# One layer of gated cross attention and ternary FFN: the context turned by DMA and joined late in each batch, and output products between the gate products of the last three tiles

## The chip, the cores and the metric

The kernel runs on one core of one Trainium2 chip. The metric is the device time of a run in microseconds (us). The kernel before takes 1268.2 us, the median of 3 runs (1267.87 to 1273.37).

## The reference, cut to what matters

```python
# x (32, 100, 512), ctx (32, 361, 512), mask (32, 361): 16 heads of 32 columns, 64 features each
q = heads(layernorm(x) @ Wq.T + bq)
k, v = heads(ctx @ Wk.T + bk), heads(ctx @ Wv.T + bv)
q1, k1 = relu(q @ Wqf.T), relu(k @ Wkf.T) * mask
kv = einsum('bhnf,bhne->bhfe', k1, v)
attn = einsum('bhmf,bhfe->bhme', q1, kv) / (q1 @ k1.sum(n) + 1e-8)
x = x + tanh(g_xattn) * (merge(attn) @ Wo.T + bo)
h = layernorm(x); h = h * rsqrt(mean(h * h) + eps) * w_norm
value, gate = split(act_quant(h) @ weight_quant(w_gv).T)       # 512 -> 2 x 2048
u = value * silu(gate)
x = x + tanh(g_ffn) * (layernorm(x) + act_quant(u) @ weight_quant(w_out).T)
# weight_quant: round(w / mean|w|) clipped to -1..1; act_quant: 127 levels of each row's largest magnitude
```

## The kernel before, in words

**Two stages.** The attention goes over 32 batches b, in 8 groups g of four (r = 0 to 3); the FFN goes over 25 tiles of 128 of the 3200 rows. Each engine has its own instruction list, written out by hand in the order in which it runs, with semaphores between the engines. SP issues nearly all DMAs from one queue, in its written order.

**A batch of the attention.** Its context (361 rows of 512) lies in SBUF as three tiles of 128, 128 and 105 rows. `transpose_ctx` (lines 1333 to 1344) turns each with four PE matmuls against an identity into a PSUM bank, so that the 512 columns stand on the partitions. From that bank ACT's `hi_ctx` (685 to 693) writes the context rounded to fp32r, and DVE's `lo_ctx` (941 to 947) the rest, bank minus hi. The large products are sums of three matmuls (`split_matmul`, 1260 to 1266), hi with hi (line 1263), with lo (1264), and lo with hi (1265). A batch's PE order in a group's later batches (r > 0) is:

```python
keys(g, r, m)                          # m = 0 to 3: 12 matmuls each, on 361 columns
transpose_ctx(g, mode, r + 1, 0); transpose_ctx(g, mode, r + 1, 1)
mapped_keys(g, r, (0, 1)); kv(b - 1); mapped_keys(g, r, (2,))
attend(b - 1, (r - 1) % GB)
values(g, r, 0); transpose_ctx(g, mode, r + 1, 2); values(g, r, 1); values(g, r, 2)
```

`mapped_keys` is the feature product of tiles 0 and 1, then 2, from ACT's copy of the keys (kT, line 796); ACT and DVE take half of each bank through Relu into `kmap` (ACT line 712, DVE line 999). `kv` (96 matmuls, line 1367) and `attend` (32, line 1382) are those of the batch before. ACT copies the denominators out (`denominators`, line 721); DVE takes their reciprocals and multiplies (`attn_rows`). DVE adds masked bias to the values (`vones`, line 1155); POOL makes that bias (line 595) and the columns of ones behind it. In a group's first batch the normalised x of four batches is turned on PE between the key products, and the query products and their feature maps follow the values.

**The banks.** A ring of two PSUM banks (`T_RING`) holds the turned x and context, a ring of four (`M_RING`) keys, mapped keys, values and queries; two more hold kv and attention. `t_take` and `m_take` let PE wait until the bank's previous user is read.

**The weights of the FFN** are made ternary beside the attention, 48 chunks of 128 x 1024. Groups 0 and 1 ("sum") load all of them, three a batch, for the sum of magnitudes. From group 2 on ("gv", "out", "last") one chunk a batch is loaded, rounded on DVE, cast by ACT to `ternb` (line 739), turned by two transposing DMAs into `w_tile` and stored to scratch DRAM (`store_w`, lines 423 to 442). For SP a batch is `load_w`, `load_ctx` (two batches ahead), `store_attn`, `store_w`, and a wait for that store.

**A tile of the FFN.** `project(t)` is the product with Wo; norm and quantisation of the row follow on DVE, POOL and ACT; `turn_h` turns it by DMA. `gate_value(t, j)` is a fourth of the gate and value products, in a ring of two bank pairs: ACT's `silu`, DVE's `products` (u, line 1067). `u_scale` finds the row's scale (us, line 1086), POOL's `round_u` (653 to 661) rounds u in two halves (line 660), ACT's `u_bf16` (774 to 780) casts them, each after the preceding tile's turn has landed, and SP's `turn_u` (538 to 545) turns each half by DMA. `down(t)` (line 1560) is the output product, 16 matmuls, and `out_row` adds the base. For the last three tiles PE has (lines 1569 to 1572):

```python
for t in range(NTILE - 3, NTILE):
    gate_values(t)
for t in range(NTILE - 4, NTILE):
    down(t)
```

and ACT runs the four `silu` of a tile ahead of the two `u_bf16` of the tile before (lines 902 to 908).

## Time and profile before

| | |
|---|---|
| median of 3 runs | 1268.2 us |
| profiled execution | 1267.5 us |
| its span on the core | 1265.8 us |
| PE busy (matmuls) | 1236.0 us, 98%, 12580 instructions |
| PE weight loads | 977.0 us, 77% |
| DVE busy | 760.4 us, 60% |
| ACT busy | 550.6 us, 44% |
| POOL busy | 251.8 us, 20% |
| DMA, mean | 98 GB/s |
| granted TensorE clock | full in all 40 slices |

PE is TensorE's matmul part, PEld its weight loads, DVE VectorE, ACT ScalarE, POOL GpSimd, SP the engine that issues the DMAs. A row of the trace names engine, line, operation and out<-in; what stands in brackets is idle time ahead of an instruction and what ended it. Times in the rows run from the start of the span.

### The profile page before, as it was taken

To read this page: it belongs to the slowest core of one execution; us is meant where nothing else is said; L and a number is where in the kernel's file an instruction comes from. 1 tells how busy PE (TensorE), PEld (TensorE's weight loads), DVE (VectorE), ACT (ScalarE), POOL (GpSimd) and SP (SyncE) were. 2 spreads that over 40 slices of the span, in tenths; PEclk is the share of its full clock that TensorE was granted. 3 is DMA by queue.
4 is the path that set the end of the run, shared out by engine and by line. 5 is a ranking of instruction groups with operands and counts; after the bars stand their busy time and mean duration, and the time that the engine had idled before them with its cause. 6 is when DMAs were issued, how large, how long until landed. Compare 5 with 4: busy or idle time off the path is not lost.

```text
span 1265.8 us, 29193 instructions
## 1 busy us (share of the span) xinstructions
PE 1236.0 (98%) x12580; PEld 977.0 (77%) x12580; DVE 760.4 (60%) x1327; ACT 550.6 (44%) x958; POOL 251.8 (20%) x208
## 2 busy tenths in 40 slices
PE   7999999999999999999999999999998999999987
PEld 6898989989888898998889899888854555555543
DVE  5255526645653663565357346535689888888874
ACT  4445454443434344343433434444354455454542
POOL 1011102000110110010011001001224344443431
PEclk9999999999999999999999999999999999999999
DMA  6234414332222333222333322252445444344423
GB/s 184 90 118 144 128 48 143 95 91 65 65 81 76 89 101 90 64 66 75 80 79 109 95 58 72 73 173 57 129 148 118 119 103 124 95 113 116 105 50 84
DMA packets 181034, 123.80 MB, mean 98 GB/s; under 512 B 121826, under 2 KB 146954, under 8 KB 180778
## 3 DMA queue, kind: packets, MB, share of 16 engines
q1 hardware_dynamic: 180682, 121.87, 35.1%
q8 instruction: 100, 1.64, 0.5%
q14 instruction: 28, 0.23, 0.1%
q10 hardware_dynamic: 224, 0.07, 0.0%
HBM read 79.83 MB, written 19.40 MB: 78 GB/s over the span
## 4 chain that ended last, share of the span: by engine, by line
PE 91%; DVE 5%; DMA 1%; issue 1%; POOL 1%; ACT 1%; SPq 0%; ACTq 0%; DVEq 0%
PE m_banks L1263 16%; PE m_banks L1265 15%; PE m_banks L1264 15%; PE m_banks L1523 7%; PE bank L1367 7%; PE m_banks L1409 7%; PE bank L1560 5%; PE bank L1523 3%; PE bank L1342 3%; PE m_banks L1496 2%; PE bank L1382 2%; PE bank L1263 1%; PE bank L1265 1%; PE bank L1264 1%; DVE u L1067 1%
## 5 line engine op out<-in xcount | busy, mean ns | idle before, releaser
L796 ACT ACTIVATE kT_qT<-m_banks,bias_col 128x361 f32<-128x361 f32 x128 | 71.8, 564 | 239.0 <-PE m_banks L1265 239.0
L1263 PE MATMUL m_banks<-ctxT_hi,wkT_hi 128*128 128x362 f32 x512 | 172.0, 336 | 0.3 <-issue 0.3
L1155 DVE SCALAR_TENSOR_TENSOR vones<-m_banks,maskT,bv_masked 128x512 f32<-128x512 f32 (+1 forms) x96 | 72.0, 750 | 163.7 <-PE m_banks L1265 162.0
L1264 PE MATMUL m_banks<-ctxT_lo,wkT_hi 128*128 128x362 f32 x512 | 168.2, 329 | 0.0
L1265 PE MATMUL m_banks<-ctxT_hi,wkT_lo 128*128 128x362 f32 x512 | 167.8, 328 | 0.0
L946 DVE TENSOR_TENSOR ctxT_lo<-bank,ctxT_hi 128x512 fp32r<-128x512 f32 (+1 forms) x95 | 62.8, 661 | 171.7 <-ACT ctxT_hi L691 171.5
L1263 PE MATMUL m_banks<-wvT_hi,ctxT_hi 128*128 128x512 f32 (+1 forms) x384 | 157.8, 411 | 0.0
L595 POOL TENSOR_TENSOR bv_masked<-bv_bc,maskT 128x1536 f32<-128x1536 f32 x32 | 89.8, 2808 | 330.3 <-DVE vones L1155 325.1
L1265 PE MATMUL m_banks<-wvT_hi,ctxT_lo 128*128 128x512 f32 (+1 forms) x384 | 151.2, 394 | 0.0
L1264 PE MATMUL m_banks<-wvT_lo,ctxT_hi 128*128 128x512 f32 (+1 forms) x384 | 150.8, 393 | 0.0
L1523 PE MATMUL m_banks<-wgvT,hT 128*128 128x512 bf16 x560 | 128.7, 379 | 9.8 <-DVE u L1067 9.7
L1523 PEld LDWEIGHTS m_banks<-wgvT,hT 128*128 128x128 bf16 x560 | 53.9, 98 | 77.4 <-DVE u L1067 13.2
L999 DVE TENSOR_SCALAR kmap<-m_banks 128x512 f32<-128x512 f32 (+1 forms) x96 | 63.4, 688 | 77.3 <-PE m_banks L1409 76.9
L1263 PEld LDWEIGHTS m_banks<-ctxT_hi,wkT_hi 128*128 128x128 f32 x512 | 96.3, 188 | 6.6 <-issue 5.5
L1264 PEld LDWEIGHTS m_banks<-ctxT_lo,wkT_hi 128*128 128x128 f32 x512 | 96.9, 189 | 0.7
L1265 PEld LDWEIGHTS m_banks<-ctxT_hi,wkT_lo 128*128 128x128 f32 x512 | 96.6, 189 | 0.0
L1367 PE MATMUL bank<-vones,kmap 128*64 128x33 f32 (+1 forms) x3072 | 95.8, 223 | 0.4 <-DVE vones L1155 0.4
L1409 PE MATMUL m_banks<-fmap_k,kT_qT 32*128 32x64 f32 (+1 forms) x3072 | 95.4, 268 | 0.8 <-DVE kmap L999 0.8
L1560 PE MATMUL bank<-woutT,uT 128*128 128x512 bf16 x400 | 90.5, 380 | 4.6 <-DMA uT<-uq 3.1
L1367 PEld LDWEIGHTS bank<-vones,kmap 128*64 128x64 f32 (+1 forms) x3072 | 92.2, 138 | 3.0 <-issue 0.9
L599 POOL COPY vones<-maskT 128x48 f32<-128x48 f32 x32 | 8.8, 275 | 426.7 <-PE bank L1367 426.7
L1409 PEld LDWEIGHTS m_banks<-fmap_k,kT_qT 32*128 32x128 f32 (+1 forms) x3072 | 86.6, 180 | 7.8 <-ACT kT_qT L796 5.0
(148 smaller groups left out, 2197.3 us busy)
## 6 DMA issues: line engine op xcount, KB each, us to landing
w_stage<-in_L_ffn_w_gv SPq DMA_DIRECT2D x32, 512.0 KB, 4.0
ctx_nat<-in_ctx SPq DMA_DIRECT2D x31, 512.0 KB, 5.0
w_stage<-in_L_ffn_w_out SPq DMA_DIRECT2D x16, 512.0 KB, 4.3
ctx_nat<-in_ctx SPq DMA_DIRECT2D x32, 210.0 KB, 5.3
attn_scratch<-attn_sb SPq DMA_DIRECT2D x32, 200.0 KB, 3.9
attn_in<-attn_scratch SPq DMA_DIRECT2D x25, 256.0 KB, 3.1
x_in<-in_x SPq DMA_DIRECT2D x25, 256.0 KB, 3.5
out_dram<-o_sb SPq DMA_DIRECT2D x25, 256.0 KB, 2.3
```

The lines of the kernel that those rows point to most:

```text
L595: pool.tensor_tensor(bv_masked[:], bv_bc[:].rearrange("p (o h) -> p o h", o=1).to_broadcast((P, NT, H)), mask_of(b, H), ALU.mult).then_inc ...
L796: nc.scalar.activation(kT[:, c, :], m_bank(("kt", r, c))[:, 0:SK], ACT.Identity, bias=bias_col[:, 1, c:c + 1]).then_inc(kt_ok, 1)
L946: nc.vector.tensor_tensor(lo, t_bank(mode, ("ctx", r, j))[:].rearrange("p (c t) -> p c t", c=KC)[:, :, 0:n], hi.bitcast(F32), ALU.subtract ...
L999: nc.vector.tensor_scalar(kmap_half(b, j, 1), kmap_banks(j, 1), 0.0, None, ALU.max).then_inc(kmap_upper, 1)
L1155: nc.vector.scalar_tensor_tensor(value_columns(j, n), m_bank(("v", r, j))[0:n, :].rearrange("p (h e) -> p h e", e=HD), maskT[0:n, j, b:b + ...
L1263: nc.tensor.matmul(out_, lh, rh, start=(k == 0), stop=False)
L1264: nc.tensor.matmul(out_, lh, rl, start=False, stop=False)
L1265: last = nc.tensor.matmul(out_, ll, rh, start=False, stop=(k == len(steps) - 1))
L1367: last = nc.tensor.matmul(kv_bank(b)[q * FD:(q + 1) * FD, p * HV:(p + 1) * HV], kmap[0:n, kmap_tile(b, j), f0:f0 + FD], vones[0:n, j, h * ...
L1409: last = nc.tensor.matmul(dst[k][0:n, cols], kT[rows, c, t0:t0 + n], fmap_k[rows, :], start=True, stop=True)
L1523: last = nc.tensor.matmul(gv_pair(n)[w][:], hT[:, t % 2, c, :], wgvT[j // 2][:, c, 2 * w + j % 2, :], start=(c == 0), stop=(c == KC - 1))
L1560: last = nc.tensor.matmul(out_bank(t)[:], uT[:, t % 2, k, :], woutT[:, k, :], start=(k == 0), stop=(k == HC - 1))
```

## The change

**Attention.** For b = 1 to 31 the PE transposes go. A transposing DMA (`turn_ctx`) reads 368 rows of the context straight from DRAM as 16-bit halves, 1024 columns, and puts them on the partitions, so that even partitions hold a number's low half and odd ones its high half. Four DMAs from SBUF to SBUF (`part_planes`) part even and odd partitions into a plane of low and one of high halves. POOL (`lower_halves`) and ACT (`upper_halves`) write the two planes into the 16-bit halves of `ctx_bits`, which lies in kmap's tiles 0 and 1. `hi_ctx` and `lo_ctx` then make hi and lo in one instruction each, from SBUF. Batch 0 keeps the PE transposes.

```diff
+            turned_ctx = flat_nat[:, 0:2 * KC * SKX].rearrange("p (k t) -> p k t", t=SKX)
+            planes = flat_nat[:, NT * H * 2:NT * H * 2 + 2 * KC * SKX].rearrange("p (w k t) -> p w k t", w=2, t=SKX)
+            ctx_bits = kmap[:].rearrange("p t f -> p (t f)")[:, 0:KC * SKX].rearrange("p (k t) -> p k t", t=SKX)
+            halves = ctx_bits.bitcast(U16).rearrange("p k (t w) -> p k t w", w=2)
...
+                    def turn_ctx(b):
+
+                        if b >= 2:
+                            sp.wait_ge(planes_ld, (b - 1) * 64)
+                        row = min(b * SK, B * SK - SKX)
+                        sp.dma_start(turned_ctx, ctx_rows[row:row + SKX, :], transpose=True).then_inc(ctx_turned, 16)
+
+                    def part_planes(b):
+
+                        sp.wait_ge(ctx_turned, b * 16)
+                        if b == 1:
+                            sp.wait_ge(ctx_t, NT)
+                        else:
+                            sp.wait_ge(upper_ok, b - 1)
+                            sp.wait_ge(lower_ok, b - 1)
+                        skip = b * SK - min(b * SK, B * SK - SKX)
+                        for w in range(2):
+                            for i in range(2):
+                                sp.dma_start(planes[i * P // 2:(i + 1) * P // 2, w, :, 0:SK],
+                                             turned_ctx[w:P:2, i:2 * KC:2, skip:skip + SK]).then_inc(planes_ld, 16)
...
+                        if 0 < b < B - 1:
+                            lower_halves(b + 1)
...
+                    def lower_halves(n):
+
+                        pool.wait_ge(planes_ld, n * 64)
+                        if n >= 2:
+                            pool.wait_ge(ctx_lo, NT + n - 1)
+                        pool.tensor_copy(halves[:, :, 0:SK, 0], planes[:, 0, :, 0:SK]).then_inc(lower_ok, 1)
...
+                    def upper_halves(n):
+
+                        act.wait_ge(planes_ld, n * 64)
+                        if n >= 2:
+                            act.wait_ge(ctx_lo, NT + n - 1)
+                        nc.scalar.activation(halves[:, :, 0:SK, 1], planes[:, 1, :, 0:SK], ACT.Copy).then_inc(upper_ok, 1)
+
+                    def hi_ctx(n):
+
+                        act.wait_ge(upper_ok, n)
+                        act.wait_ge(lower_ok, n)
+                        if n >= 2:
+                            act.wait_ge(v_mm, (n - 1) * NT)
+                        nc.scalar.activation(ctxT[n % 2][0][:, :, 0:SK], ctx_bits[:, :, 0:SK], ACT.Copy).then_inc(ctx_hi, 1)
...
+                    def lo_ctx(n):
+
+                        dve.wait_ge(ctx_hi, NT + n)
+                        hi, lo = (t[:, :, 0:SK] for t in ctxT[n % 2])
+                        nc.vector.tensor_tensor(lo, ctx_bits[:, :, 0:SK], hi.bitcast(F32), ALU.subtract).then_inc(ctx_lo, 1)
```

ACT and DVE do this late in the batch before:

```diff
-                                if turns:
-                                    hi_ctx(g, mode, r + 1, 0)
+                                kv_copy(b - 1)
                                 for j in range(NT - 1):
                                     kmap_lower_out(b, j)
-                                if turns:
-                                    hi_ctx(g, mode, r + 1, 1)
-                                kv_copy(b - 1)
-                                kmap_lower_out(b, NT - 1)
                                 denominators(b - 1)
                                 if g == WO_GROUP:
                                     setup_weight("o", r, LATER_DONE + r)
+                                if turns:
+                                    upper_halves(b + 1)
+                                kmap_lower_out(b, NT - 1)
+                                if turns:
+                                    hi_ctx(b + 1)
                                 if mode == "sum":
-                                    magnitudes(g, r, range(SUM_PER_SLOT - 1))
+                                    magnitudes(g, r, range(SUM_PER_SLOT))
                                 else:
                                     ternary_bf16(g, r)
-                                if turns:
-                                    hi_ctx(g, mode, r + 1, 2)
-                                if mode == "sum":
-                                    magnitudes(g, r, range(SUM_PER_SLOT - 1, SUM_PER_SLOT))
...
-                                        lo_ctx(g, mode, r + 1, j - 1)
-                                elif j == 1:
-                                    if g == WO_GROUP:
...
-                                    if turns and t < 0:
-                                        lo_ctx(g, mode, r + 1, 2)
+                                elif j == 0 and g == WO_GROUP:
...
-                                    lo_ctx(g, mode, r + 1, 2)
-                                if t == 0 and j == 0:
-                                    lo_ctx(g, mode, r + 1, 2)
+                                    lo_ctx(1)
+                                if not opening and j == 0:
+                                    dve.wait_ge(kmap_mm, 2 * b + 2)
+                                    kmap_upper_out(b, NT - 1)
+                                    if turns and t < 0:
+                                        lo_ctx(b + 1)
```

kmap's tiles move by one and stand in one buffer; so `kv` comes ahead of the mapped keys, and tile 2's mapped keys go behind the first value product. Values take the ring of two banks, the turned x that of four.

```diff
+            T_RING = []
+            for r in range(GB):
+                T_RING += [("wo", r, 0)] + [("v", r, j) for j in range(NT)]
...
             for r in range(GB):
-                M_RING += [("kt", r, c) for c in range(KC)] + [("kmap", r, i) for i in range(2 * HPC)]
-                M_RING += [("wo", r, 0)] + [("v", r, j) for j in range(NT)]
+                for c in range(KC):
+                    M_RING += ([("x", 0, c)] if r == 0 else []) + [("kt", r, c)]
+                M_RING += [("kmap", r, i) for i in range(2 * HPC)]
...
             def kmap_tile(b, j):
 
-                return 2 * NT - 2 if j == NT - 1 else b % 2 * 2 + j
+                return NT - 1 + j
...
                                 pe.wait_ge(wq_ld, 16)
-                            elif turns:
-                                transpose_ctx(g, mode, r + 1, 0)
-                                transpose_ctx(g, mode, r + 1, 1)
+                                pe.wait_ge(setup_lo, WV_DONE)
+                                pe.wait_ge(x_lo, 3)
                             else:
-                                project(1)
-                            if not opening:
+                                if b == B - 1:
+                                    t_take(g, ("wo", r, 0))
+                                    project(1)
+                                kv(b - 1)
                                 pe.wait_ge(kt_ok, (b + 1) * KC)
                                 mapped_keys(g, r, (0, 1))
-                                kv(b - 1)
-                                mapped_keys(g, r, (2,))
-                            if r == 1:
-                                pe.wait_ge(qmap_ok, (g + 1) * NP)
-                            if opening:
-                                pe.wait_ge(setup_lo, WV_DONE)
-                            else:
+                                if r == 1:
+                                    pe.wait_ge(qmap_ok, (g + 1) * NP)
                                 attend(b - 1, (r - 1) % GB)
...
                             for j in range(NT):
+                                if opening and j == 1:
+                                    pe.wait_ge(x_lo, 4)
                                 values(g, r, j)
                                 if opening:
                                     for m in range(j, j + 1 + j // 2):
                                         setup_weight("q", m, WV_DONE + m)
-                                    transpose_ctx(g, mode, r + 1, j)
-                                elif j == 0 and turns:
-                                    transpose_ctx(g, mode, r + 1, 2)
-                            if g == SUM_GROUPS and r == 0:
-                                pe.wait_ge(wstat_step, 2)
+                                elif j == 0:
+                                    if g == SUM_GROUPS and r == 0:
+                                        pe.wait_ge(wstat_step, 2)
+                                    mapped_keys(g, r, (2,))
```

On SP the turned weight chunk is stored a batch later, and the group's order is new. DVE's row statistics and normalisation of the next group's x go to the start of batches r = 2 and r = 3.

```diff
                         for r in range(GB):
+                            b = g * GB + r
+                            if b + 1 < B:
+                                part_planes(b + 1)
+                            if b > SUM_GROUPS * GB:
+                                store_w(b - SUM_GROUPS * GB - 1)
                             if r == 1 and mode != "last":
                                 load_x(g + 1)
                             load_w(g, mode, r)
-                            if r < 2:
-                                load_ctx(g, r + 2)
-                            elif mode != "last":
-                                load_ctx(g + 1, r - 2)
-                            b = g * GB + r
...
                             if b >= 2:
                                 store_attn(b - 2)
+                            if b + 2 < B:
+                                turn_ctx(b + 2)
                             if b == B - 1:
                                 load_gate_value(1)
                             if mode != "sum":
-                                store_w(g, mode, r)
-
-                                sp.wait_ge(w_st, ((g - SUM_GROUPS) * GB + r + 1) * 16)
+                                turn_w(b - SUM_GROUPS * GB)
```

**The last three tiles.** PE's gate products and output products alternate. ACT casts u of a tile ahead of the next tile's silu. In the last tile each j has a maximum of its own, and DVE rounds and casts the first half of u (`last_first_half`), POOL and ACT the second; SP turns each half after its signal.

```diff
                     for t in range(NTILE - 3, NTILE):
                         gate_values(t)
-                    for t in range(NTILE - 4, NTILE):
-                        down(t)
+                        down(t - 1)
+                    down(NTILE - 1)
...
                     for t in range(NTILE - 2, NTILE):
+                        u_bf16(t - 1, 0)
+                        u_bf16(t - 1, 1)
                         for j in range(JB):
                             silu(t, j)
-                        u_bf16(t - 1, 0)
-                        u_bf16(t - 1, 1)
-                    u_bf16(NTILE - 1, 0)
                     u_bf16(NTILE - 1, 1)
...
-                        if j % 2:
+                        if t == NTILE - 1:
+                            dve.wait_ge(u_ok, n + 1)
+                            nc.vector.tensor_reduce(um[:, j:j + 1], u[:, cols], AX_X, ALU.max, apply_absolute_value=True
+                                                    ).then_inc(um_step, 1)
+                        elif j % 2:
...
-                            sp.wait_ge(uq_ok, t * 2 + w + 1)
+                            if t < NTILE - 1:
+                                sp.wait_ge(uq_ok, t * 2 + w + 1)
+                            elif w == 0:
+                                sp.wait_ge(last_half, 2)
+                            else:
+                                sp.wait_ge(uq_ok, t * 2 + w)
...
-                    turn_u(NTILE - 3)
-                    turn_u(NTILE - 2)
-                    store_tile(NTILE - 4)
-                    turn_u(NTILE - 1)
                     for t in range(NTILE - 3, NTILE):
-                        store_tile(t)
+                        turn_u(t)
+                        store_tile(t - 1)
+                    store_tile(NTILE - 1)
...
+                        for w in range(1 if t == NTILE - 1 else 0, 2):
                             half = slice(w * HID // 2, (w + 1) * HID // 2)
...
+                    def last_first_half():
+
+                        half = slice(0, HID // 2)
+                        dve.wait_ge(us_ok, NTILE)
+                        dve.wait_ge(uq_ok, 2 * NTILE - 2)
+                        nc.vector.tensor_scalar(uround[:, half], u[:, half], us[:, 3:4], ROUND, ALU.mult, ALU.add
+                                                ).then_inc(last_half, 1)
+                        dve.wait_ge(last_half, 1)
+                        dve.wait_ge(uT_ld[NTILE % 2], turned(NTILE - 2, 2))
+                        nc.vector.tensor_scalar(uq[:, half], uround[:, half], -ROUND, None, ALU.add).then_inc(last_half, 1)
...
+                    out_row(NTILE - 4)
                     for t in range(NTILE - 2, NTILE):
                         for j in range(JB):
                             products(t, j)
                         u_scale(t)
-                    for t in range(NTILE - 4, NTILE):
-                        out_row(t)
+                        if t == NTILE - 1:
+                            last_first_half()
+                        out_row(t - 1)
+                    out_row(NTILE - 1)
```

## Rows read from the trace of the kernel before

**Rows 1.** Part 4 of the page: the chain that ended last, by line.
```profile
PE m_banks L1263 16%; PE m_banks L1265 15%; PE m_banks L1264 15%; PE m_banks L1523 7%; PE bank L1367 7%; PE m_banks L1409 7%; PE bank L1560 5%; PE bank L1523 3%; PE bank L1342 3%; PE m_banks L1496 2%; PE bank L1382 2%; PE bank L1263 1%; PE bank L1265 1%; PE bank L1264 1%; DVE u L1067 1%
```

**Rows 2.** Timeline of PE: start us, us, engine, line, op, out<-in, xcount [idle before].
```profile
646.40 1.03 PE L1342 MATMUL bank<-ident,ctx_nat 128*128 128x128 f32 x8
647.37 2.01 PE L1409 MATMUL m_banks<-fmap_k,kT_qT 32*128 32x64 f32 x64
649.31 2.99 PE L1367 MATMUL bank<-vones,kmap 128*64 128x33 f32 x96
...
653.13 0.92 PE L1382 MATMUL bank<-qmap,kv_sb 64*64 64x100 f32 x32
653.98 0.50 PE L1263 MATMUL m_banks<-wvT_hi,ctxT_hi 128*128 128x512 f32 x1
...
656.88 0.52 PE L1342 MATMUL bank<-ident,ctx_nat 105*128 105x105 f32 x4
657.17 0.48 PE L1263 MATMUL m_banks<-wvT_hi,ctxT_hi 128*128 128x512 f32 x1
657.49 0.39 PE L1264 MATMUL m_banks<-wvT_lo,ctxT_hi 128*128 128x512 f32 x1
...
670.83 1.03 PE L1342 MATMUL bank<-ident,ctx_nat 128*128 128x128 f32 x8
```

**Rows 3.** Stretches: us, busy (x) of PE PEld DVE ACT POOL, PEclk, DMA, GB/s.
```profile
638.43:662.85 24.42, 24.42 (x321) 22.02 (x320) 15.39 (x26) 9.19 (x17) 3.94 (x3) 1.00 0.31 77
1217.66:1265.80 48.14, 35.58 (x161) 15.15 (x160) 25.52 (x51) 14.93 (x20) 7.37 (x7) 0.99 0.28 66
```

**Rows 4.** Stretches, line 1342 alone: us, PE (x) PEld (x), PEclk, DMA, GB/s.
```profile
60.00:900.00 840.00, 46.76 (x360) 41.82 (x360) 1.00 0.32 91
```

**Rows 5.** Groups by line: busy us, mean ns of one, idle before and releaser.
```profile
L780 ACT ACTIVATE uq<-uround 128x1024 bf16<-128x1024 f32 x50 | 52.4, 1055 | 40.1 <-POOL uround L660 33.8 <-DMA uT<-uq 5.5
...
L946 DVE TENSOR_TENSOR ctxT_lo<-bank,ctxT_hi 128x512 fp32r<-128x512 f32 (+1 forms) x95 | 62.8, 661 | 171.7 <-ACT ctxT_hi L691 171.5
...
L660 POOL TENSOR_SCALAR uround<-u,us 128x1024 f32<-128x1024 f32 x50 | 55.5, 1123 | 159.5 <-DVE us L1086 159.5
...
L595 POOL TENSOR_TENSOR bv_masked<-bv_bc,maskT 128x1536 f32<-128x1536 f32 x32 | 89.8, 2808 | 330.3 <-DVE vones L1155 325.1
```

**Rows 6.** Timeline of ACT, the denominators of that batch.
```profile
654.12 2.02 ACT L721 ACTIVATE recip<-bank 32x400 f32<-32x400 f32 x4 [0.25 <-PE bank L1382]
```

**Rows 7.** DMA issues: KB each where listed, median us to landing.
```profile
ctx_nat<-in_ctx SPq DMA_DIRECT2D x32, 210.0 KB, 5.3
...
uT<-uq SPq DMA_TRANSPOSE x50, 3.2
...
w_tile<-ternb SPq DMA_TRANSPOSE x48, 2.5
```

**Rows 8.** Timeline of SP's queue: start us, us until issued.
```profile
657.25 2.54 SPq L430 DMA_TRANSPOSE w_tile<-ternb  x2
```

**Rows 9.** Waits of PE: releaser, total us, count, longest.
```profile
PE m_banks L1523 <- DVE u L1067: 9.7, 6, 2.3
```

**Rows 10.** Timelines of POOL and ACT in the last three tiles.
```profile
1231.46 2.22 POOL L660 TENSOR_SCALAR uround<-u,us 128x1024 f32<-128x1024 f32 x2 [10.86 <-DVE us L1086]
...
1248.91 2.22 POOL L660 TENSOR_SCALAR uround<-u,us 128x1024 f32<-128x1024 f32 x2 [6.51 <-DVE us L1086]
...
1253.29 2.00 ACT L780 ACTIVATE uq<-uround 128x1024 bf16<-128x1024 f32 x2 [5.46 <-DMA uT<-uq]
```

**Rows 11.** Stretch at the very end, columns as in rows 3.
```profile
1264.00:1265.80 1.80, 0.00 (x0) 0.00 (x0) 0.00 (x0) 0.00 (x0) 0.00 (x0) 0.71 0.39 146
```

**Rows 12.** Timelines of DVE and POOL, the rounding of h.
```profile
1214.67 1.59 DVE L1058 TENSOR_SCALAR hround<-h,hs 128x512 f32<-128x512 f32 x1
1214.69 1.29 POOL L623 TENSOR_TENSOR xb<-x_in,bo_bc 128x512 f32<-128x512 f32 x1
...
1225.39 0.49 DVE L1058 TENSOR_SCALAR hround<-h,hs 128x512 f32<-128x512 f32 x1
```

## Prediction of the time

> **What bounds the kernel now.** I read the chain of waits first, since shares of busy time average unlike stages: the entries of its list by line are PE's all but the last, the key and value products (lines 1263 to 1265) in front, and PE's line 1342, the turning of ctx_2048, has 3% [rows 1]. Then PE through one middle batch: from one group of eight transposes (646.40) to the next (670.83) are 24.43 us, and no row has idle time in brackets [rows 2]. The stages say the same: from 638.43, where that batch's key products begin, to 662.85 PE is busy 24.42 of 24.42 us at full clock, DVE 15.39, ACT 9.19, POOL 3.94; from 1217.66 on, however, PE is busy only 35.58 of 48.14 [rows 3]. So through the attention PE's own instructions are the time, and one removed there is won if nothing else comes late; at the end a chain of small dependent steps decides.
>
> **The transposes that go.** In a batch the eight for tiles 0 and 1 hold PE from 646.40 to 647.37, 0.97 us; the four for tile 2 from 656.88 to 657.17, 0.29; and the matmul behind these lasts until 657.49, 0.32, where twelve value products take 653.98 to 656.88, 0.24 each: 0.97 + 0.29 + 0.08 = 1.34 us [rows 2]. 360 of them lie in 60 to 900 us [rows 4], 12 in each of the batches b = 1 to 30: 30 x 1.34 = 40.2 us. The chain's share, 3% of 1265.8 us for all 384, gives 0.099 each, 35.6 for 360 and 38 with the 0.08s [rows 1]: the lower end. The upper end is 43: the new order changes the kind of operand once less a batch, for at most 0.1. The period becomes 23.1 us.
>
> **What takes their place,** on a clock with t = 0 at a batch's first key product. PE by the lengths of rows 2: keys to 8.0, kv to 10.9, mapped keys 0 and 1 to 12.8, attend to 13.7, values 0 to 16.5, mapped keys 2 to 17.4, values 1 and 2 to 23.1. The next batch's context must have left DVE (ctx_lo) by then.
> ACT now passes over 1444 elements twice (upper halves, hi) where it made one pass from PSUM in three pieces. 1024 from SBUF take 1055 ns [rows 5], so 1444 take 1.5 us. The denominators end 2.2 us after attend, as now (653.98 and 656.14) [rows 2, 6]: 15.9. Upper halves then end at 17.4, the Relu of tile 2 at 18.1, hi at 19.6. DVE's lo is at most today's three pieces of 661 ns [rows 5], 2.0 us: 21.6. **The slack is 1.5 us** in all but a group's first batch, which has its query products besides. No row shows a 16-bit pass with a strided write: it may cost as the 32-bit one, 1.5, or a multiple; I take 1.5, the same engine and count, and keep 4.5, three passes, for the range. Below 3.0 nothing is late.
> POOL's join lies between 1.6 us (1024 in 1123 ns) and 2.6 (1536 in 2808) [rows 5]; it stands behind the masked bias (t = 0.9 to 3.7) and is needed by 18.
> DMA: 128 KB turned land 2.5 us after issue, 256 KB after 3.2, so a context's 736 KB after about 2.5 + 608/128 x 0.7 = 5.8 us [rows 7]. That is from SBUF and the new source is DRAM; at the bytes per us of the slowest context load, 210 KB in 5.3, it would be 18.6 [rows 7], which I keep as the far end. The four parting DMAs of 180 KB are issued some 0.5 apart and land, at that load's 5.3, by 6.8.
> SP: part_planes of the next batch stands behind turn_w, which waits for ACT's ternb: at t = 20.7 behind hi, plus 2.5 for its two transposes [rows 8], t = 0.1 of the next batch. The planes land at 7 and are needed at 15.9. turn_ctx follows store_attn and the planes (t = 7), lands near 13 and is needed 10 us later; what it holds back, turn_w, waits for ACT anyway. In the "sum" batches the third load_w holds SP until the first magnitude, t = 21; turn_ctx then lands 6 us into the next batch, behind a 512 KB load, and the planes at 13, three early. With 18.6 us of turning these seven batches would each wait about 5.5, 38 in all.
> At nothing: kv, now ahead of the mapped keys, needs its bank from attn_rows, which DVE leaves 3 us before; the last kT copy (ACT to 8.7) is covered by kv's 2.9; values on two banks, as values 2 need tile 0's copy, done three us before; store_w a batch later, kmap in one buffer, the moved statistics. If the cover of kT went, 0.7 a batch.
> **Opening:** 12 transposes less (-1.3), but values 0 now wait for the third piece of xT_lo, which comes about as much later: 0, within 1.
>
> **The last three tiles.** PE has 35.6 us of work from 1217.66 on [rows 3] and waits for DVE's u up to 2.3 us at a time [rows 9]. The new order puts an output product of 3.5 between the gate products, yet ACT now casts u of the old tile ahead of the new tile's silu, where the silu came first. Tile 22's rounding ends at 1233.68 [rows 10]; its second cast (1.06) ends at 1234.8, and the first silu (0.7, an estimate) now starts behind it: each of the last two tiles falls back about 1.7 us, so the scales that POOL takes up at 1248.91 [rows 10] come near 1252.2, and one gate product waits 3 us. Against that the last cast no longer waits 5.46 us for the preceding turn: it ended at 1255.29 [rows 10]; now it ends 1.1 + 1.1 behind 1252.2, and with DVE doing the first half the two turns issue from 1253.9, 1.27 each [rows 8], the second landing at 1258.4 [rows 7], within 0.5 of where it does now. At full clock the tail gives 0. But the work ahead ends at 1217.66 + 32.1 + 3 = 1252.8, so PE stands idle 5.6 us. After its last matmul, with nothing more to do, the granted clock falls: mean 0.71 over 1264.0 to 1265.8 [rows 11], while all waits of up to 2.3 us kept it at 1.00. I take the last product at the lower level, 1.2 GHz: +3.5 (from -2 to +7, if the 3 us wait lowers it too).
> DVE's rounding of 512 elements takes 0.49 us alone and 1.59 while POOL works [rows 12]. The Trainium skill (SBUF — State Buffer, "SBUF: two separate sides") has VectorE, in its two-port modes or with two SBUF inputs, and GpSimd hold one port pair in turn, the loser blocked for a whole instruction; these rows agree. By that rule the last tile's two halves, started on DVE and POOL by the same signal, would lose up to 1.1 us to each other (1232 in all), and lo, which had one PSUM input and now has two from SBUF, could be held by POOL's join, were that 12 us later than on my clock.
>
> **The sum.** The profiled execution took 1267.5 us (span 1265.8 and 1.7 around it), 0.7 under the median of 1268.2. 1267.5 - 40.2 + 0 + 3.5 = 1230.8: **1231 us**.
>
> **Rivals.**
> (a) The join is late in part. For: 1.5 us of slack and a 16-bit pass in no row. Against: an ACT pass that moves as many elements as the 32-bit one should cost as much. Every us above 3.0 costs one in each of the 23 batches not followed by query products: at 4.5, 1231 + 34 = 1265; at 4.0, 1254.
> (b) The DMA chain replaces PE as the bound, and the kernel is slower. Turning waits for the planes and the planes for turning: from t = 7, turning plus 6.8 must end by 23.1 + 15.9, so it decides from 25 us for a context, 30 GB/s, and eats the whole gain at 27. For: a DRAM source read in 16-bit columns is in no row. Against: 128 KB for 0.7 us more is 187 GB/s [rows 7]. At 35 us every batch waits 10: 1231 + 30 x 10 = 1531.
> (c) The end does gain: if the casts don't hold silu back, PE loses its 9 us of waits but for the last turn and the clock stays: 1222. Against: ACT's written order.
> (d) No change: seven "sum" batches at 18.6 us of turning take 38 back, 1268.
>
> **How the numbers follow.** The forecast, with 1222 to 1236 as its own range, 0.66; (a) 0.14, from 1236 to 1265; (c) 0.05; (d) 0.05; (b) 0.10. Faster by over 0.5%, about what a measurement of this kernel can tell from no change: 0.85; within it 0.05; slower 0.10. The range takes in the forecast, (c) and half of (a), 1221 to 1250.
>
> **What would show it.** Right: line 1342 with 24 matmuls, a period of 23.1 us with PE busy throughout, lo ending near 21.6, planes landed by t = 7, a turn in about 6 us. Wrong: PE idle ahead of the first key product, released by lo. If ACT's pass is then above 3 us it is (a); if ACT itself waits for planes, (b) or (d). In the tail: a wait near 3 us, one near 5.6, and the last 16 matmuls at 0.43 us each; at 0.22 the clock term is wrong.

## The result, and the profile after

The changed kernel takes 1269.0 us (median of 20 runs, 1261.6 to 1271.7) beside 1273.4 for the kernel before, now in 20 runs (1267.9 to 1280.1): the ratio is 0.9955, 95% interval 0.9941 to 0.9968, some 5.7 us less. 1231 was forecast, with a range of 1221 to 1250: faster, but by a seventh of the expected. The trace of the kernel before on which the forecast stands was one of its fastest executions; a second one is among the experiments. One correction to the description ahead of the prediction: the weights of the FFN are 24 chunks, not 48; each is loaded twice, which makes 48 loads.

The page of the changed kernel: span, busy time, granted clock and DMA share in 40 slices, packets and queues.

```profile
span 1266.1 us, 28567 instructions
...
PE 1219.1 (96%) x12208; PEld 946.2 (75%) x12208; DVE 734.3 (58%) x1269; ACT 594.4 (47%) x926; POOL 307.0 (24%) x238
...
PEclk9999899989999999999999999999999999999998
DMA  9188565566687557576657848594554354443413
...
DMA packets 294863, 147.12 MB, mean 116 GB/s; under 512 B 215105, under 2 KB 271977, under 8 KB 294610
...
q1 hardware_dynamic: 294514, 145.24, 58.9%
q8 instruction: 97, 1.59, 0.6%
```

PE has 372 matmuls fewer, but is busy only 16.9 us less, and the clock is below full in two slices of the first fourth. The data queue q1 goes from 35.1% to 58.9% of the DMA engines' time. From the timeline of PE I took the start of each batch's first key product; a batch's period goes from one to the next. The table has their sums for every trace of this study, the variants of the experiments included (us; "1 to 8" are the periods of batches 1 to 8, "from 31" goes to the end of the span):

| kernel | to batch 1 | 1 to 8 | 9 to 30 | from 31 | span |
|---|---|---|---|---|---|
| before, the execution of the rows | 54.4 | 224.9 | 609.3 | 377.1 | 1265.8 |
| before, a second execution | 56.8 | 224.8 | 609.5 | 378.6 | 1269.7 |
| changed | 57.2 | 239.3 | 589.5 | 380.1 | 1266.1 |
| changed, old end | 57.5 | 235.9 | 588.1 | 377.0 | 1258.5 |
| changed, light loads | 60.5 | 228.8 | 589.2 | 380.2 | 1258.6 |
| before, copies early | 56.1 | 246.4 | 609.4 | 376.8 | 1288.6 |
| before, copies late | 55.8 | 230.8 | 609.9 | 378.4 | 1274.8 |
| changed, long runs | 60.9 | 226.3 | 586.2 | 378.9 | 1252.2 |
| changed, turn gated | 61.1 | 222.6 | 588.8 | 381.6 | 1254.1 |
| long runs, old end | 57.6 | 225.6 | 586.4 | 378.6 | 1248.1 |
| long runs, gated, old end | 58.3 | 222.6 | 586.1 | 378.6 | 1245.6 |
| long runs, gated, two silu first | 59.2 | 222.2 | 586.1 | 378.7 | 1246.3 |
| long runs, gated, old end, four banks | 58.5 | 220.4 | 585.9 | 379.7 | 1244.5 |
| the same, x late | 57.6 | 220.1 | 593.5 | 379.9 | 1251.2 |

Against the trace of before, the changed kernel wins 19.9 us in batches 9 to 30, loses 14.4 in batches 1 to 8, 2.8 ahead of them and 3.0 behind: +0.3.

So the loss has a place, batches 1 to 8. Batches 0 to 7 load three weight chunks each; batch 8 loads one, but batch 7's last load (250.35) holds the planes that go out in it back to 258.46. PE's timeline in batch 4, columns as in rows 2:

```profile
141.88 2.99 PE L1436 MATMUL bank<-vones,kmap 128*64 128x33 f32 x96
144.80 1.77 PE L1478 MATMUL m_banks<-fmap_k,kT_qT 32*128 32x64 f32 x50
148.87 1.12 PE L1478 MATMUL m_banks<-fmap_k,kT_qT 32*128 32x64 f32 x14 [2.30 <-issue]
149.92 1.61 PE L1451 MATMUL bank<-qmap,kv_sb 64*64 64x100 f32 x32
...
152.23 0.77 PE L1340 MATMUL bank<-wvT_hi,ctxT_hi 128*128 128x512 f32 x1
```

PE stops behind the 50th of 64 mapped-key matmuls, where the code has no wait, and goes on 2.30 us later; the releaser is "issue", that is, nothing that the profile shows. Below, a "stop" is such an idle time of PE without a releaser. The same trace in stretches, columns as in rows 3 (the DMA share is the packets' time over that of 16 engines and can pass 1):

```profile
142.20:146.60 4.40, 4.37 (x142) 4.19 (x138) 0.55 (x1) 1.00 (x3) 0.15 (x1) 1.00 1.13 154
146.60:148.90 2.30, 0.03 (x4) 0.03 (x4) 0.00 (x0) 0.00 (x0) 1.82 (x2) 0.79 0.73 272
148.90:154.60 5.70, 5.70 (x56) 4.86 (x57) 1.62 (x3) 4.03 (x8) 0.00 (x0) 0.50 0.02 7
154.60:160.00 5.40, 5.40 (x52) 4.27 (x51) 2.49 (x4) 3.99 (x4) 0.00 (x0) 0.99 0.01 3
```

Ahead of the stop the DMA share is 1.13: the planes' four DMAs (issued from 137.5) and two loads of 512 KB (from 140.2) are in the queue. Behind it the granted clock is 0.50, 1.2 GHz, for 5.7 us: a value product takes 0.43 us, not 0.23. Batches 6 and 8 look alike (stops of 3.31 and 3.16 us, ending at 217.05 and 271.12). The three batches are 6.4, 5.1 and 5.3 us longer than before, where 1.1 less each was normal: 20 us for three stops of 8.8 us together, the slow clock behind them, and in batch 4 also waits of 1.07 us for ctx_lo and 1.7 for xT_lo.

What PE lacks there, by the DMA view, are its own instructions. DMA carries them too: the queue q8, "instruction", has 97 packets and 1.59 MB, 65 bytes for each of PE's 2 x 12208 matmuls and weight loads, 16.4 KB a packet. That this queue is PE's is worked out from counts, not read, but the counts leave little room: with the entries in which PE only waits, the fourteen traces have 255.8 to 256.1 entries of PE a packet. The DMA view of 140.0 to 147.9, the 7.9 us up to the restart:

```profile
q1 hardware_dynamic: 1183, 1.38, 111.6%
q8 instruction: 1, 0.02, 0.9%
```

One packet of instructions in 7.9 us, in the very stretch in which PE takes most of them: kv, the mapped keys and attend are 192 small matmuls, each with its weight load, in 5.9 us, which by 65 bytes each is 25 KB, one and a half packets. The narrowest window that holds that packet, 146.5 to 146.6:

```profile
q8 instruction: 1, 0.02, 69.3%
```

It begins as PE stops (146.57). In the stops of batches 6 and 8 the packet begins 0.8 and 0.4 us behind the beginning of the stop (214.5 for 213.74, 268.3 for 267.96), and PE goes on 2.3 to 2.8 us behind the packet's beginning in all three. That is the rule in this study: of the 48 stops of 0.25 us or more from batch 1 on, in all fourteen traces, 47 end 2.2 to 3.6 us behind the beginning of a packet of q8, whether they last 0.3 us or 4.0; one ends 5.0 us behind it. The Trainium skill (Runtime: NRT & Kernel Launch, "Instruction fetch mechanics") says that each engine streams its instructions in blocks of 16 KiB over a DMA queue of its own while it executes, and that the cost of a new block is mostly hidden. The size agrees; that it is hidden holds in most of batches 9 to 30, and not here.

### The profile page after: what moved, and what is told of

Its sections match the earlier page's. It is cut to its first block, busy times and chain, and to the rows that moved or that the text cites. A ratio compares the mean times of both kernels' runs of the same rounds, so it can differ in the third digit from the quotient of the medians.

```text
span 1266.1 us, 28567 instructions
## 1 busy us (share of the span) xinstructions
PE 1219.1 (96%) x12208; PEld 946.2 (75%) x12208; DVE 734.3 (58%) x1269; ACT 594.4 (47%) x926; POOL 307.0 (24%) x238
## 3 DMA queue, kind: packets, MB, share of 16 engines
q1 hardware_dynamic: 294514, 145.24, 58.9%
q8 instruction: 97, 1.59, 0.6%
## 4 chain that ended last, share of the span: by engine, by line
PE 83%; DVE 6%; DMA 5%; issue 2%; ACT 2%; POOL 1%; SPq 1%; ACTq 0%; DVEq 0%
PE bank L1340 9%; PE m_banks L1340 8%; PE bank L1341 8%; PE bank L1342 8%; PE m_banks L1341 8%; PE m_banks L1342 8%; PE m_banks L1589 7%; PE bank L1436 7%; PE m_banks L1478 7%; PE bank L1626 5%; PE bank L1589 3%; DMA ctx_nat<-in_ctx 2%; PE bank L1451 2%; PE m_banks L1561 2%; DMA w_stage<-in_L_ffn_w_gv 1%
## 5 line engine op out<-in xcount | busy, mean ns | idle before, releaser
L1340 PE MATMUL bank<-wvT_hi,ctxT_hi 128*128 128x512 f32 (+1 forms) x384 | 160.7, 418 | 1.2 <-DVE xT_lo L1038 1.0
L1341 PE MATMUL bank<-wvT_lo,ctxT_hi 128*128 128x512 f32 (+1 forms) x384 | 153.3, 399 | 3.3 <-issue 3.3
L1342 PE MATMUL bank<-wvT_hi,ctxT_lo 128*128 128x512 f32 (+1 forms) x384 | 153.3, 399 | 0.0
L1217 DVE SCALAR_TENSOR_TENSOR vones<-bank,maskT,bv_masked 128x512 f32<-128x512 f32 (+1 forms) x96 | 71.5, 747 | 82.2 <-PE bank L1342 79.4
L643 POOL COPY kmap<-ctx_nat 128x1444 uint16<-128x1444 uint16 x31 | 56.7, 1829 | 235.7 <-DMA ctx_nat<-ctx_nat 235.7
L1340 PEld LDWEIGHTS m_banks<-ctxT_hi,wkT_hi 128*128 128x128 f32 x512 | 96.9, 189 | 10.8 <-issue 5.6
L706 POOL TENSOR_SCALAR uround<-u,us 128x1024 f32<-128x1024 f32 x49 | 54.8, 1130 | 162.9 <-DVE us L1151 162.9
## 6 DMA issues: line engine op xcount, KB each, us to landing
ctx_nat<-ctx_nat SPq DMA_DIRECT2D x124, 180.5 KB, 6.1
```

Source lines behind the costliest of these rows:

```text
L643: pool.tensor_copy(halves[:, :, 0:SK, 0], planes[:, 0, :, 0:SK]).then_inc(lower_ok, 1)
L1217: nc.vector.scalar_tensor_tensor(value_columns(j, n), t_bank(("v", r, j))[0:n, :].rearrange("p (h e) -> p h e", e=HD), maskT[0:n, j, b:b + ...
L1340: nc.tensor.matmul(out_, lh, rh, start=(k == 0), stop=False)
L1341: nc.tensor.matmul(out_, lh, rl, start=False, stop=False)
L1342: last = nc.tensor.matmul(out_, ll, rh, start=False, stop=(k == len(steps) - 1))
```

## The experiments

The theory: PE waits for instructions that are late because the DMA engines are full in its stretch of small matmuls. Its rivals: the new order of instructions stalls PE by itself; the context is joined late; the amount of DMA counts and not its place. The edits are shown shortened; in them `<-` stands for a DMA from right to left.

**Loads cut.** In the loads for the sum of magnitudes:

```diff
+ part = WC if n < 2 else WC // 4
- w_stage[:, n % 2, :] <- w_chunk(n)
+ w_stage[:, n % 2, 0:part] <- w_chunk(n)[:, 0:part]      # w_gv: the first 128 of both m
```

> The changed kernel, but of the weight chunks that are loaded for the sum of magnitudes in the first eight batches only a quarter is loaded (the first two excepted), so the scale of the ternary weights is not the reference's. Theory 'PE waits for its instructions': they come by DMA too and stand behind the parted planes and the weight loads; with 0.4 MB in place of 1.5 MB a batch the three idle times of 2.3 to 3.3 us without a releaser (batches 4, 6, 8) go, the clock stays at 1.00 there, and some 20 us go: 1246 to 1250, with a period of 23.4 us in batches 5, 6 and 7. Rival 'the new instruction order stalls PE by itself': the three idle times stay, 1266 to 1270. Rival 'only the late context': 2 to 4 us go, those of the waits for ctx_lo in batches 2 to 4.

Measured: 1260.6 us (median), 0.9912 of before (0.9890 to 0.9934). The stops are still there, at 0.49, 2.39 and 1.95 us in batches 4, 6 and 8 (and 0.40 in batch 2), and batches 1 to 8 take 228.8 us in place of 239.3. So the loads are about half of it, and the theory's 1246 to 1250 was missed: the planes with the quarter that is left still fill the engines (in the 6 us ahead of the stop of batch 6 the DMA share is 1.15, in the changed kernel 1.14). Against "the order by itself": the same instructions stop for 4.8 us in these three batches in place of 8.8. In the opening this trace is 3.3 us longer than the changed kernel's; the part on the opening below comes back to that.

**The kernel before with copies.** Nobody reads what they write:

```diff
+ def copies(b):                         # called ahead of load_w, 0 < b < 8
+     sp.wait_ge(kt_mm, b * KC + KC)     # behind the last key product
+     for w in range(2):
+         for i in range(2):             # 64 partitions x 4 runs of 722 bytes
+             sp.dma_start(copied[w][i * P // 2:(i + 1) * P // 2], spare[w:P:2, i:2 * KC:2, 0:SK])
```

> The kernel before with one thing added: in batches 1 to 7 four DMAs from SBUF to SBUF of the planes' shape (64 partitions, runs of 722 bytes, 180 KB each), behind the last key product, whose data nobody reads. Theory 'PE waits for its instructions': the old instruction order now shows idle times of PE of 2 to 4 us without a releaser in one to four of these batches, and the granted clock at 0.5 behind them: 8 to 25 us longer than the kernel before, 1276 to 1293 for the profiled execution. Rival 'the new instruction order': none of that, within 2 us of the kernel before. If the loads come late, PE or ACT waits for w_stage and not without a releaser; that would be a third answer, a late third magnitude.

Measured: 1294.2 us, 1.0182 of before (1.0149 to 1.0214). Every one of the seven batches with copies now has a stop, 0.83 to 3.26 us, 9.8 in all, and none of batches 8 to 30 has one. PE in its batch 4, in the old instruction order:

```profile
156.18 0.74 PE L1402 MATMUL bank<-qmap,kv_sb 64*64 64x100 f32 x22
160.17 0.50 PE L1402 MATMUL bank<-qmap,kv_sb 64*64 64x100 f32 x10 [3.26 <-issue]
...
161.27 0.78 PE L1283 MATMUL m_banks<-wvT_hi,ctxT_hi 128*128 128x512 f32 x1
```

The same stretch, columns as in rows 3:

```profile
152.30:156.90 4.60, 4.60 (x157) 4.25 (x151) 2.57 (x4) 2.82 (x6) 0.27 (x1) 1.00 1.25 107
156.90:160.20 3.30, 0.04 (x7) 0.03 (x4) 0.10 (x1) 0.01 (x1) 0.00 (x0) 1.00 0.98 250
160.20:164.00 3.80, 3.80 (x21) 3.10 (x21) 0.00 (x0) 3.23 (x6) 0.00 (x0) 0.57 0.18 63
```

It stops behind the 22nd of 32 attend matmuls with a DMA share of 1.25 ahead of it and the one instruction packet at 156.8, 0.1 us ahead of the stop at 156.91; and the clock falls as in the changed kernel. So the new order is not needed for the stops. Batches 1 to 8 of this run are 21.6 us longer than in the second execution of before: 9.8 of stops, 3.0 of waits for ctx_lo (batches 2 and 6, the context loads now stand behind the copies); most of the rest goes with mean clocks of 0.94, 0.88 and 0.96 in batches 1, 3 and 4.

**The same copies late.** They wait for the attention products, ahead of the third load:

```diff
-     sp.wait_ge(kt_mm, b * KC + KC)
+     sp.wait_ge(attn_mm, b)             # called behind store_attn; load_w's third load behind it
```

> The kernel before with the same extra copies that nobody reads (batches 1 to 7, 722-byte runs), but issued behind the attention products and, as in the gated variant, ahead of the third weight load, not behind the last key product. Theory 'instructions stand in the queues in the stretch of small matmuls': idle times of PE without a releaser in these batches under 0.5 us, within 5 us of the kernel before (1268 to 1278), where the early copies cost 20.8 us. Rival 'the amount counts': 1285 to 1297 again.

Measured: 1273.5 us, 1.0011 of before (0.9993 to 1.0030). One stop is left, 1.94 us in batch 1, and it ends at 72.45, ahead of that batch's copies (from 74.84): x, weight loads and the next context are in the queue there, at a DMA share of 0.87. By the two ratios the same bytes cost 23 us in one place and 1.4 in the other, which is within the noise: the amount alone does not decide, the place does. That fewer bytes in the bad place help, the light loads have shown.

**The turn gated.** The changed kernel with two lines on SP:

```diff
+ if b: sp.wait_ge(attn_mm, b)
  turn_ctx(b + 2)
+ if mode == "sum": load_w(g, mode, r, range(2, 3))   # the first two loads stay where they were
```

> The changed kernel with the same DMAs at another time: the turn of the context waits for the attention products of the batch, and in the first eight batches the third weight load stands behind it; so the turn falls beside the value products, the parting beside the key products of the next batch. Theory 'PE's instructions stand in the DMA queues in its stretch of small matmuls (kv, mapped keys, attend: some 192 with their weight loads in 6 us)': the queues are empty in that stretch, the idle times without a releaser in batches 4, 6 and 8 go to under 0.5 us, periods of 23.4 us from batch 1 on: 1240 to 1250 beside a kernel before of 1268 to 1273. Rival 'the amount of DMA in a batch counts, not where it falls': the stalls move to another place of the batch, and the time stays at 1262 to 1270. Rival 'the gate makes the join late': waits for ctx_lo ahead of the first key products, over 1270.

Measured: 1253.3 us, 0.9829 (0.9793 to 0.9865), so 15.7 us under the changed kernel by a wait and a load moved behind it. Batch 4 from kv to attend, on PE and as a stretch, columns as in rows 2 and 3:

```profile
145.01 2.99 PE L1440 MATMUL bank<-vones,kmap 128*64 128x33 f32 x96
147.94 2.01 PE L1482 MATMUL m_banks<-fmap_k,kT_qT 32*128 32x64 f32 x64
149.88 0.92 PE L1455 MATMUL bank<-qmap,kv_sb 64*64 64x100 f32 x32
...
143.50:150.00 6.50, 6.50 (x174) 6.16 (x176) 2.29 (x4) 1.34 (x4) 0.28 (x1) 1.00 0.14 37
```

The DMA share is 0.14 where it was 1.13, and this is the DMA view of the same 6.5 us:

```profile
q1 hardware_dynamic: 528, 0.20, 11.6%
q8 instruction: 2, 0.03, 2.1%
```

Two packets of instructions in 6.5 us. The first of them lies in 144.9 to 145.0:

```profile
q8 instruction: 1, 0.02, 59.1%
```

That is at the first kv matmul (145.01). In the changed kernel, whose instructions on PE are the same, the packet came 4.7 us behind the first kv matmul (146.5 for 141.88), when PE had run dry. Counted in PE's matmuls and weight loads, the 11th, 17th and 22nd packet of the queue begin 292, 231 and 216 later in the changed kernel than here, which are the packets at its stops in batches 4, 6 and 8; the packets right ahead of them and right behind them begin within 24 of the same place. The 14th and the 20th begin 110 and 123 later and cost no stop. There is no stop in batches 3 to 8. The time is 3 us above what was expected: stops of 1.22, 0.69 and 0.71 us are left in batches 1, 2 and 30, and the opening (61.1) and the end (381.6) are both on the long side.

**Longer runs.** Nearly the same bytes (184.0 KB a DMA for 180.5), turned by four DMAs of 256 columns so that a plane's run is 2944 bytes:

```diff
- sp.dma_start(turned_ctx, ctx_rows[row:row + SKX, :], transpose=True)
+ for k in range(KC):
+     sp.dma_start(turned_ctx.rearrange("p (i k) t -> p k i t", i=2)[:, k],
+                  ctx_rows[row:row + SKX, 2 * k * P:2 * (k + 1) * P], transpose=True)
- planes[..., w, :, 0:SK] <- turned_ctx[w:P:2, i:2 * KC:2, skip:skip + SK]
+ planes[..., w, :, :]    <- turned_ctx[w:P:2, i * KC:(i + 1) * KC, :]
```

> The changed kernel with the same bytes in fewer and longer runs: the context is turned by four DMAs of 256 columns, placed so that the planes' DMAs read and write runs of 2944 bytes in place of 722. Theory 'PE waits for its instructions behind planes and loads': the planes now land in 3 us or less in place of 6.1, the queue in front of an instruction fetch is shorter, and one to three of the three stalls go: 1248 to 1262. If the bytes and not the runs count, the planes still take some 6 us and the stalls stay: 1266 to 1270. Rival 'four turns in place of one hold SP and the turning takes longer': planes later, PE waits for ctx_lo in more batches, over 1270.

Measured: 1252.7 us, 0.9851 (0.9828 to 0.9874). The DMA issues of the changed kernel, then of this one:

```profile
ctx_nat<-ctx_nat SPq DMA_DIRECT2D x124, 180.5 KB, 6.1
...
ctx_nat<-in_ctx SPq DMA_TRANSPOSE x31, 7.5
```

```profile
ctx_nat<-ctx_nat SPq DMA_DIRECT2D x124, 184.0 KB, 4.5
...
ctx_nat<-in_ctx SPq DMA_TRANSPOSE x124, 4.0
```

The planes land in 4.5 us, not in the 3 that I expected, and that is enough: the waits for ctx_lo in batches 2 to 4 are gone (0.32, 0.88 and 1.07 us in the changed kernel), the stops are 0.49, 1.94 and 1.57 us, and the small ones of batches 16, 24, 26 and 30 go too (9 to 30: 586.2).

**The old end.** PE, ACT, DVE, POOL and SP run the last three tiles as before:

```diff
  for t in range(NTILE - 3, NTILE):
      gate_values(t)
-     down(t - 1)
- down(NTILE - 1)
+ for t in range(NTILE - 4, NTILE):
+     down(t)
```

> The changed attention with the last three tiles in the order of the kernel before. In the changed kernel's trace the end, from the first gate product of tile 22 on, takes 49.66 us (1216.44 to 1266.1), before 48.14. Theory 'the end costs' (casts ahead of silu, a gap of 6.74 us ahead of the last output product, and that product at the lower clock): 48.1 from that product on, 1.5 us less in all, some 1267 for a profiled execution of 1266 to 1268. Rival 'the end gains and the loss is elsewhere': this stretch is no shorter, and the time stays or rises. Either way the stalls of PE in batches 4, 6 and 8 stay, as nothing there changes.

Measured: 1267.5 us (median), 0.9949 of before (0.9926 to 0.9971), 1.5 under the changed kernel, which the intervals don't tell apart; the profiled execution, 1260.7, was the fastest of its runs. In its trace the end, from the first gate product of tile 22 on, takes 48.03 us. On the long runs the same edit:

> Runs of 2944 bytes with the last three tiles as in the kernel before, and no gate. From the run with long runs alone (1252.7 median) minus the end's 1.5 to 3: 1249.5 to 1251.5, with the stalls of 0.5, 1.9 and 1.6 us in batches 4, 6 and 8 still there. If the end's cost was the state of the clock in one execution only, no difference: 1252 to 1254.

Measured: 1250.9 us, 0.9817 (0.9785 to 0.9848), 1.8 under the long runs alone: as expected, though again within the intervals.

**The casts behind two silu.** The changed end with this on ACT, on the attention with long runs and gate:

```diff
- u_bf16(t - 1, 0); u_bf16(t - 1, 1)
- for j in range(JB): silu(t, j)
+ silu(t, 0); silu(t, 1)
+ u_bf16(t - 1, 0); u_bf16(t - 1, 1)
+ silu(t, 2); silu(t, 3)
```

> The changed order of the last three tiles with one edit on ACT, on the attention with long runs and the gated turn: in each of the last two tiles two silu come ahead of the two casts of the tile before and two behind, where the change has all four behind. The end from the first gate product of tile 22 took 48.03 to 48.13 us with the old order in four traces, 49.66 to 51.12 with the changed one in three. Theory 'the casts ahead of silu push each tile back by 1.2 to 1.7 us': u of the last two tiles is made that much earlier, the wait ahead of the gate product of 2.8 to 3.0 us shrinks to 2.3 or less, the last scales come 2 to 3 us earlier and the end takes 46.5 to 48.5 us; 1244 to 1248 in all, beside 1246.2 with the old end. Rival 'the gap of 6.7 us ahead of the last output product and the clock behind it are the cost, wherever the casts stand': as the output products still lie ahead of that gap, 49 us or more, 1247 to 1250.

Measured: 1247.6 us, 0.9801 (0.9777 to 0.9824), the end 48.28 us: in the range of the first theory, and not for its reason. The scales come 34.58 us behind the first gate product, 34.56 in the changed kernel: nothing was won there, as an output product now waits 1.67 us for its turn. PE's last two products:

```profile
1231.78 4.96 PE L1637 MATMUL bank<-woutT,uT 128*128 128x512 bf16 x16 [2.73 <-DMA uT<-uq]
1239.36 3.63 PE L1637 MATMUL bank<-woutT,uT 128*128 128x512 bf16 x16 [2.62 <-DMA uT<-uq]
```

The one gap of 6.74 us has become two of 2.73 and 2.62; the product behind the first runs slow in part (4.96 us), the last one at full clock (3.63). Neither theory had that.

**Long runs, gate and old end together.**

> All three at once: runs of 2944 bytes for the planes, the gated turn, and the last three tiles as in the kernel before. If the parts add up: the changed attention without stalls (about 32 us under the kernel before in batches 1 to 30), an opening 2 to 5 us longer, an end as before: 1240 to 1246. If the gate takes back what the long runs give (join late), 1250 or more.

Measured: 1246.2 us, 0.9782 (0.9753 to 0.9811), the lowest median here, 25 us under the kernel before of the same comparison and 0.2 above the range expected. One stop of 1.9 us is left in batch 1, with the clock at 0.50 behind it (28.6 us in place of 23.4).

**Two edits on top of it.** First, the first batch's key products on four banks:

```diff
+ def kt_bank(g, r, c): return bank[M_BANKS[c]] if g == 0 and r == 0 else m_bank(("kt", r, c))
```

> The fastest so far (long runs, gated turn, old end) with one edit: in the very first batch the four key products take four PSUM banks, as in the kernel before; in the changed ring the x jobs stand between them also where x takes other banks, so that the third key product waits for ACT's copy of the first (0.8 to 0.96 us in every run with the new ring, in none with the old one). Theory 'the ring makes the opening longer': that wait goes, and with it the stretch at half clock behind it (25 key products in 5.7 us in place of 4.1): batch 1 begins at 54.5 to 56.5 in place of 57.2 to 61.1, 1.5 to 4 us less, 1242 to 1245. Rival 'the opening is longer for the value products that wait for xT_lo (0.95 us) and for what DMA the turn adds': batch 1 still begins after 57, within 1 us of 1246.

Measured: 1246.6 us, 0.9798 (0.9770 to 0.9826): nothing won, as the rival had it. The wait for ACT's kT copy is gone (0.83 or 0.96 us in the other traces with the new ring), but now the value products that follow a wait of 0.95 us for xT_lo are slow, in stretches:

```profile
30.00:31.40 1.40, 0.49 (x6) 0.29 (x4) 0.84 (x3) 0.96 (x3) 0.00 (x0) 0.70 0.36 51
31.40:36.70 5.30, 5.26 (x13) 4.04 (x14) 0.37 (x1) 0.00 (x0) 1.81 (x1) 0.50 0.02 3
```

Twelve of them take 5.3 us in place of 2.9. Then, also with the load of x behind the gate:

```diff
- if r == 1 and mode != "last": load_x(g + 1)      # ahead of load_w
+ if r == 1 and mode != "last": load_x(g + 1)      # behind turn_ctx(b + 2)
```

> The same with the 800 KB load of the next group's x moved behind the gated turn. In the run with the gate batch 1 still has an idle time of 1.9 us without a releaser and the clock at 0.5 behind it (28.64 us in place of 23.4), with planes, x and two weight loads in the queues at once from its 2nd to its 18th us. Theory 'instructions stand in the queues': with 0.8 MB less in that stretch the stall shrinks below 1 us or goes: 2 to 5 us less than without the edit, 1238 to 1243. Rival: the row statistics, at the beginning of the batch behind, now wait for x and delay the key products' banks or the vones: no gain or 1 to 3 us more.

Measured: 1252.3 us, 0.9836 (0.9811 to 0.9861), so 5.7 us worse. Batch 1 is clean as expected (23.41 us), but batches 14 and 22 now stop for 1.21 and 2.32 us. The planes go out at the same time of the batch as without the edit (409.06 in batch 14, which starts at 408.79; 409.85 for 409.58 without), but x, issued at 405.41, is now ahead of them: the last of them lands 10.8 us into the batch, not 7.4, and a store and a load behind it. So the DMA share is 1.01 to 1.10 in the first 4 us of kv and mapped keys (416.79 to 420.79), where without the edit it is 0.68 and then 0. The gain went into the same mechanism in another place.

**The kernel before once more.**

> The kernel before once more, for the trace of a second execution. Its profiled execution took 1267.5 us, the fastest of its runs, where the later median is 1271 to 1273. Theory 'that execution was a lucky one in its opening': the first key product later than 9.17 us and at half the speed, batch 1 beginning at 55.5 to 57 us, all periods from there on the same within 0.3. Rival: the difference lies in batches 1 to 8 or in the end.

Measured: 1271.4 us in that execution. Batches 1 to 30 agree with the first trace to 0.02 us in the sum; the opening is 2.4 us longer, as the theory had it, and the stretch from batch 31 on 1.5, as the rival had it. So the trace of the prediction was fast by 3.9 us in its two ends.

## Why the prediction was wrong

Between the forecast and the profiled execution (1268.1) lie 37 us: 25.1 in batches 1 to 8, 9.6 in 9 to 30, 2.8 in the opening, and 0.5 less behind batch 30 than was added for the end.

**The part on what takes the transposes' place: this step failed.** It costed each DMA by when its data are needed, found slack for all, and put them at nothing. That reading holds: in batch 22 (642.99 to 666.48) lo ends at 664.65, 21.66 us behind the first key product, where 21.6 was worked out; ACT's pass over 16-bit halves, kept open between 1.5 and 4.5 us, takes 1.85. The groups by line of the changed kernel, columns as in rows 5:

```profile
L743 ACT ACTIVATE kmap<-ctx_nat 128x1444 uint16<-128x1444 uint16 x31 | 57.3, 1848 | 8.4 <-DMA ctx_nat<-ctx_nat 7.9
L1007 DVE TENSOR_TENSOR ctxT_lo<-kmap,ctxT_hi 128x1444 fp32r<-128x1444 f32 x31 | 51.6, 1663 | 52.8 <-ACT ctxT_hi L751 52.8
```

What it left out is who else uses the DMA engines. The question "what will a new transfer collide with" was asked of data alone; PE's instructions were not among those that wait. In batches 1 to 8, where the sum has 10.7 us to win, 14.4 were lost. The early and the late copies show in the old kernel that the place of the transfers makes the stops, the gate shows it in the new; that it is the instructions that come late is read from the packets. The trace of before could have raised the question: it has one such stop, in batch 31, behind the 11th of 32 attend matmuls, with four loads of FFN weights in the queue (issued from 896.86) and a packet of q8 that begins 2.5 us ahead of the restart:

```profile
906.91 0.74 PE L1382 MATMUL bank<-qmap,kv_sb 64*64 64x100 f32 x21 [1.05 <-issue]
...
898.50:905.90 7.40, 7.37 (x208) 6.51 (x206) 3.58 (x8) 2.20 (x5) 0.99 (x2) 1.00 0.84 275
```

**The transposes that go: the mechanism right, the term too large.** 1.34 us a batch was forecast, 1.01 to 1.12 came in most batches. The twelve transposes' own 1.26 us and the 0.08 of the slower matmul behind them are gone, but some 0.28 came back at other places where the kind of matmul changes: in batch 22 of the changed kernel the last value product ahead of tile 2's mapped keys takes 0.33 us (659.57 to 659.90), the first behind them 0.34, the last key product ahead of kv 0.25, where their neighbours take 0.23 and 0.17. The prediction had put such a change at a gain of at most 0.1. In batches 9 to 30 that is 23.3 us (586.1 in the best variant, against [rows 2] in 22 batches 29.5), of which the changed kernel has 19.9: the rest are its small stops. The prediction's sign of 24 transposes left was a slip of counting: the twelve of batch 0 are left.

**Opening: 0 within 1 was forecast, 2.8 measured, of which 2.4 is the lucky trace.** The 1.3 us won against a wait of the value products came as worked out. Missed were the wait of the third key product for ACT's first copy, as the new ring leaves two banks for four key products, and the stretches at half clock that come with the waits in some executions. With and without them batch 1 begins between 57.2 and 61.1 in the changed variants; what decides among these is not shown.

**The last three tiles: right in kind.** One gate product waits 2.79 us where 3 was forecast, the gap ahead of the last product is 6.74 where 5.6 was, and the last product runs partly at the lower clock. PE's timeline at the end of the changed kernel, columns as in rows 2:

```profile
1234.95 1.90 PE L1589 MATMUL m_banks<-wgvT,hT 128*128 128x512 bf16 x8 [2.79 <-DVE u L1127]
...
1247.35 3.63 PE L1626 MATMUL bank<-woutT,uT 128*128 128x512 bf16 x16
1257.72 5.07 PE L1626 MATMUL bank<-woutT,uT 128*128 128x512 bf16 x16 [6.74 <-DMA uT<-uq]
```

It takes 5.07 us in place of 3.63, so 1.4 more and not 3.5: the clock came back within it. The end as a whole takes 49.66 us in place of 48.14 [rows 3], +1.5, and by two pairs of medians 1.5 and 1.8, each within its intervals. Over all traces the changed end takes 49.6 to 51.1 us (four), the old one 48.0 to 48.1 in six, but 49.2 to 51.0 in three whose clock falls there; in the changed four it falls too. How much of the 1.5 us is the order's own is not shown. The halves of the last tile, begun on one signal, do hold each other up: POOL's takes 1.68 us where 1.12 is the mean of one in [rows 5], and DVE's cast of 1024 elements, which begins while POOL's half runs, 1.50 where its rounding of the same shape, just before, took 0.75.

**The rivals.** (a), the join late in part, is there in batches 2 to 4 with 2.3 us, by late planes and not by a slow pass. (b), the DMA chain as the bound, had the right resource and the wrong path: what waits for the DMA engines is not the context, and the chain has room to spare from batch 9 on. (c) did not come. (d), no change, was nearest in the number, by loaded batches that lose what the others win; the reason it gave, a turn of 18.6 us, is not what the trace has (7.5). It had a chance of 0.05, which was too little for a change that adds 23 MB of transfers (123.8 to 147.1), some of them in the busiest stretch.

## What to carry to other kernels

When work moves from an engine to DMA, look in the slices with the highest DMA share at what the engine with the most instructions does there: a stretch of small instructions needs a fetch every 4 us (16.4 KB at 25 KB in 5.9 us), and a full queue lets it run dry without a releaser in the trace. Put large transfers beside large instructions: one wait on the issuing queue and one load moved behind it were worth 16.7 us in batches 1 to 8, where the change was meant to bring 10.7. Ask of every idle time without a releaser, in the trace of before too, what the DMA engines do ahead of it. And take a second trace of the kernel before when its runs spread by 1%: ends that differ by 4 us are no property of the code.

## What the runs showed of the hardware

- A stop of PE without a releaser inside a run of matmuls that has no wait in the code came with one instruction packet in 7.9 us and DMA shares of 1.13 to 1.25 (in other stops also of 0.84 to 0.89); with a share of 0.14 there were two packets in 6.5 us and no stop. PE went on 2.2 to 3.6 us behind the packet's beginning in 47 of 48 stops. The packet itself is not much longer (1.1 us of one engine's time, 0.95 in the free stretch: 69.3% and 59.1% of 1.6); it begins 4.7 us later in PE's program, 292 matmuls and weight loads. That it waits in the queue behind data is the likeliest reading, and no trace here shows the queue.
- The granted clock fell to 0.50 in or behind most stops of 1.9 to 4.0 us, for 3 to 7 us, but stayed at 1.00 behind one of 1.94 us (long runs, batch 6). It also fell behind a stop of 0.49 us (light loads, batch 4) and at the beginning of a wait of 0.95 us in the opening, and stayed at 1.00 behind waits of 2.19 and 2.29 us in the end of the kernel before; the length of an idle time alone did not tell.
- With the planes' copies from SBUF to SBUF in runs of 722 bytes, and behind them a store and a load, slices of 1 us of batch 22 moved 102 to 139 GB/s at a share of 1.1 to 1.2 (645 to 650 in the changed kernel); with runs of 2944 bytes 133 to 188 at 1.0 to 1.1 (628 to 633 in the best variant). The planes landed in 6.1 and 4.5 us.
